# Attention with the value matmuls three steps behind the scores, and W2's low parts formed twice

**Profile.** The page is one execution under the profiler, slowest core; times in us unless marked ns, Lnnn a source line. Parts: engine busy times, 40 slices in busy tenths (PEclk is TensorE's granted clock), DMA queues, the critical chain, the costliest instruction groups (busy, mean ns, idle before and its releaser), DMA issues.

```text
span 1590.4 us, 22898 instructions
## 1 busy us (share of the span) xinstructions
PE 1487.8 (94%) x6972; PEld 1050.1 (66%) x6972; DVE 1237.5 (78%) x2221; ACT 1169.4 (74%) x2302; POOL 275.0 (17%) x233
## 2 busy tenths in 40 slices
PE   8999996899989999999999998998999986999998
PEld 6788884566656656656666665665665654788886
DVE  7977776687977887889788788797788866877776
ACT  5888883378678676786776867867777673888886
POOL 4400002432031030220211203203103021500000
PEclk8999998799999999999999999999999997999999
DMA  2411110132431432424324324243143332311111
GB/s 89 134 34 40 46 38 0 32 36 8 37 42 8 38 31 22 37 14 39 35 14 39 18 29 44 9 37 42 8 38 18 30 37 27 88 41 40 36 36 46
DMA packets 47941, 57.17 MB, mean 36 GB/s; under 512 B 14864, under 2 KB 30914, under 8 KB 45762
## 3 DMA queue, kind: packets, MB, share of 16 engines
q1 hardware_dynamic: 47840, 55.95, 26.8%
HBM read 28.94 MB, written 1.18 MB: 19 GB/s over the span
## 4 chain that ended last, share of the span: by engine, by line
PE 74%; DMA 9%; DVE 7%; issue 5%; ACT 4%; SPq 1%; POOL 0%; DVEq 0%; ACTq 0%; POOLq 0%
PE bank L1194 7%; DMA sums<-raw 7%; PE bank L1121 6%; PE bank L1171 6%; PE bank L1196 6%; PE bank L1195 6%; PE bank L1172 6%; PE bank L1031 5%; PE bank L978 5%; PE bank L1033 5%; PE bank L1032 5%; PE bank L979 5%; PE bank L980 5%; PE bank L1093 4%; PE bank L1098 2%
## 5 line engine op out<-in xcount | busy, mean ns | idle before, releaser
L651 ACT ACTIVATE hbuf<-bank 128x512 f32<-128x512 f32 (+3 forms) x640 | 342.5, 535 | 252.8 <-PE bank L1172 110.3
L904 DVE TENSOR_TENSOR w_hi<-hbuf,w_hi 128x512 fp32r<-128x512 f32 (+3 forms) x640 | 424.9, 665 | 100.2 <-ACT w_hi L653 57.5
L840 DVE TENSOR_REDUCE max_part<-bank 128x1 f32<-128x512 f32 (+3 forms) x640 | 378.5, 602 | 67.6 <-PE bank L1124 39.8
L653 ACT ACTIVATE w_hi<-bank 128x512 fp32r<-128x512 f32 (+3 forms) x640 | 340.2, 532 | 0.0
L573 ACT ACTIVATE hbuf<-bank,b1T 128x512 f32<-128x512 f32 x320 | 225.0, 703 | 57.8 <-PE bank L980 47.5
L1194 PE MATMUL bank<-w_hi,w_lo 128*65 128x512 f32 (+1 forms) x320 | 130.1, 407 | 30.9 <-DVE w_hi L904 29.3
L798 DVE TENSOR_TENSOR q_rows_B<-hbuf,q_cross_B 128x512 fp32r<-128x512 f32 x160 | 115.3, 728 | 52.3 <-ACT q_cross_B L575 51.8
L798 DVE TENSOR_TENSOR k_rows_B<-hbuf,k_cross_B 128x512 fp32r<-128x512 f32 x160 | 115.0, 729 | 44.5 <-ACT k_cross_B L575 44.4
L1121 PE MATMUL bank<-w_lo,w_hi 65*128 65x512 f32 (+2 forms) x320 | 138.9, 448 | 1.1 <-DVE max_part L840 0.5
L1171 PE MATMUL bank<-w_hi,w_lo 67*128 67x512 f32 (+1 forms) x320 | 128.0, 400 | 9.7 <-ACT w_hi L653 6.1
L1194 PE MATMUL bank<-w_hi,v_B 128*65 128x512 f32 (+1 forms) x320 | 124.7, 390 | 12.6 <-DVE w_hi L904 12.5
(11 more groups left out here) (155 smaller groups left out, 2863.6 us busy)
## 6 DMA issues: line engine op xcount, KB each, us to landing
qk_stage<-w_rows SPq DMA_DIRECT2D x64, 256.0 KB, 3.2
qk_stage<-in_L_ffn_W SPq DMA_DIRECT2D x28, 256.0 KB, 2.9
xnT_lo<-w_lo SPq DMA_DIRECT2D x8, 512.0 KB, 8.4
xnT_hi<-w_hi SPq DMA_DIRECT2D x8, 512.0 KB, 10.0
w_lo<-raw SPq DMA_DIRECT2D x32, 128.0 KB, 6.3
k_cross_B<-k_rows_B SPq DMA_DIRECT2D x8, 512.0 KB, 6.2
q_cross_B<-q_rows_B SPq DMA_DIRECT2D x8, 512.0 KB, 7.9
gate<-raw SPq DMA_DIRECT2D x32, 128.0 KB, 6.4
```

What stands on the lines that cost most here:

```text
L651: act.activation(prob[:, n % 2, 0:width], bank[n % 2][:, 0:width], ACT.Exp, scale=SCALE)
L653: act.activation(prob_hi[:, n % 4, 0:width], bank[n % 2][:, 0:width], ACT.Exp, scale=SCALE)\
L840: dve.reduce_max(max_part[:, i, part:part + 1], bank[ring[c % len(ring)]][:, 0:width], axis=AX.X)\
L904: dve.tensor_tensor(prob_lo[:, n % 2, 0:width], prob[:, n % 2, 0:width], prob_hi[:, n % 4, 0:width].bitcast(F32), ALU.subtract).then_inc(p ...
```

**Old kernel.**

| | before |
|---|---|
| time, median of 3 runs | 1590.5 us (1590.42 to 1594.34) |
| the profiled execution | 1592.22 us, span 1590.4 us |
| PE busy (weight loads PEld) | 1487.8 us, 94% (1050.1 us, 66%) |
| DVE busy | 1237.5 us, 78% |
| ACT busy | 1169.4 us, 74% |
| POOL busy | 275.0 us, 17% |
| chain that ended last | PE 74%, DMA 9%, DVE 7%, issue 5%, ACT 4% |
| DMA sums<-raw in that chain | 7% |

**Computes.**

```python
def ffn(x):                                   # 2048 tokens x 128; 2 shared + 8 routed experts, hidden 512
    sh = gelu(einsum('td,sdh->sth', x, sW1) + sb1[:, None, :])
    shared = (einsum('sth,shd->std', sh, sW2) + sb2[:, None, :]).mean(axis=0)
    w = top2_softmax_weights(x @ rW + rb)     # (tokens, 8), two entries not zero
    h = gelu(einsum('td,edh->eth', x, W1) + b1[:, None, :])
    y = einsum('eth,ehd->etd', h, W2) + b2[:, None, :]
    return shared + einsum('te,etd->td', w, y)

def attn(x):                                  # 16 heads of 64, 2048 tokens, causal
    k, v = split((x @ w_kv_down) @ w_kv_up)
    q = x @ w_q
    att = softmax(where(causal, q @ k.T * 64 ** -0.5, -inf))
    return (att @ v) @ w_out

x = x + 0.5 * ffn(layernorm(x))
x = x + attn(layernorm(x))
x = x + 0.5 * ffn(layernorm(x))
```

**Patch.** The value matmuls of a step are issued three steps after its scores, where it was two. The high parts of the probabilities get 6 slots (4 before), the low parts 4 (2 before) and the float32 values 3 (2 before). The new slots lie in the first four of W2's low parts and in the last four tiles of the residual. So W2's low parts are all formed anew for the second FFN (ten loads and ten subtractions where there were four), and these four tiles of the residual are stored to DRAM before the attention and loaded back at its end. The other lags move too: copy 3 to 4, reciprocal 6 to 8, multiplication 12 to 13, projection 14 to 15, return 16 as before. The gap from the reciprocal to the multiplication is thus five steps where it was six.

```diff
--- before.py
+++ after.py
@@ -92,7 +92,8 @@
-    WEIGH_LAG, COPY_LAG, INVERT_LAG, NORM_LAG, PROJECT_LAG, RETURN_LAG = 2, 3, 6, 12, 14, 16
+    WEIGH_LAG, COPY_LAG, INVERT_LAG, NORM_LAG, PROJECT_LAG, RETURN_LAG = 3, 4, 8, 13, 15, 16
+    HI_RING, LO_RING, PROB_RING = 6, 4, 3
     with ExitStack() as ctx:
         def sb(name, shape, dt=F32):
@@ -116,8 +117,8 @@
         w1_lo = sb("w1_lo", [P, ALL, HID], F32R)
         w2_hi = sb("w2_hi", [P, ALL, HT, P], F32R)
         V1 = TILES * (DH + 1)
-        W2_KEPT = ALL - 2 * V1 // HID
-        w2_lo_kept = sb("w2_lo_kept", [P, W2_KEPT, HT, P], F32R)
+        W2_OWN = ALL - 2 * V1 // HID
+        w2_lo_own = sb("w2_lo_own", [P, W2_OWN, HT, P], F32R)
         v_B = sb("v_B", [P, 2 * V1], F32R)
         b1T = sb("b1T", [P, ALL, HT])
         b2T = sb("b2T", [P, ALL])
@@ -153,8 +154,12 @@
         q_rows = {"A": w1_hi_flat[0:DH + 3, 0:T], "B": q_rows_B[:]}
         MAX_AT = {"A": DH + 1, "B": 0}
-        prob_hi = w1_hi_flat[:, T:2 * T].rearrange("p (r c) -> p r c", c=BANK)
-        prob_lo = w1_hi_flat[:, 2 * T:2 * T + 2 * BANK].rearrange("p (r c) -> p r c", c=BANK)
+
+
+        w1_slots = w1_hi_flat[:, T:2 * T + 2 * BANK].rearrange("p (r c) -> p r c", c=BANK)
+        w2_slots = w2_lo_own[:].rearrange("p e h d -> p e (h d)")
+        prob_hi = [w1_slots[:, i, :] for i in range(4)] + [w2_slots[:, i, :] for i in range(2)]
+        prob_lo = [w1_slots[:, 4 + i, :] for i in range(2)] + [w2_slots[:, 2 + i, :] for i in range(2)]
         k_cross = {"A": xnT_lo, "B": sb("k_cross_B", [P, T], F32R)}
         k_rows = {"A": w1_lo_flat[0:DH + 3, 0:T], "B": k_rows_B[:]}
@@ -165,7 +170,7 @@
         v_lo_0 = {"A": w1_lo_flat[:, T + V1:T + 2 * V1].rearrange("p (a d) -> p a d", d=DH + 1),
                   "B": v_B[:, V1:2 * V1].rearrange("p (a d) -> p a d", d=DH + 1)}
         v_stage = hbuf[:, 2:4, :].rearrange("p a (b d) -> p (a b) d", d=DH)
-        prob = hbuf[:, 0:2, :]
+        prob = [hbuf[:, i, :] for i in range(2)] + [resid[:, TILES - GQ:TILES, :].rearrange("p a c -> p (a c)")]
         oT = hbuf[:, 4:4 + GROUPS, :]
         max_part = sb("max_part", [P, TILES, GROUPS])
         max_q = sb("max_q", [P, TILES])
@@ -187,10 +192,13 @@
         w_rows = [nc.dram_tensor(f"w_rows_{f}", [E, T], F32).ap() for f in range(2)]
+
+        resid_rest = nc.dram_tensor("resid_rest", [P, GQ, P], F32).ap()
+
         def w2_lo(e):
-            if e < W2_KEPT:
-                return w2_lo_kept[:, e, :, :]
-            at = (e - W2_KEPT) * HID
+            if e < W2_OWN:
+                return w2_lo_own[:, e, :, :]
+            at = (e - W2_OWN) * HID
             return v_B[:, at:at + HID].rearrange("p (h d) -> p h d", d=P)
         RING = 4
@@ -231,6 +239,7 @@
         w2_hi_ready, w2_lo_ready = sem("w2_hi_ready"), sem("w2_lo_ready")
         w_spread = [sem(f"w_spread_{i}") for i in range(RING)]
         w_stored = sem("w_stored")
+        resid_stored, resid_loaded = sem("resid_stored"), sem("resid_loaded")
         h_split, weighted, ffn_mm, ffn_added = sem("h_split"), sem("weighted"), sem("ffn_mm"), sem("ffn_added")
         gate_mm, gap_ready, gap_exp = sem("gate_mm"), sem("gap_ready"), sem("gap_exp")
         gate_ready, wT_mm, wT_copied = sem("gate_ready"), sem("wT_mm"), sem("wT_copied")
@@ -253,7 +262,7 @@
         CR_GELU, CR_Y, CR_YA, CR_HS = HT, 2, 8, 2 * HT
-        CR_ST, CR_PV, CR_O, CR_MX, CR_OP, CR_PS = 2, 4, 2, 2, 1, 2
+        CR_ST, CR_PV, CR_O, CR_MX, CR_OP, CR_PS = 2, HI_RING, 2, 2, 1, PROB_RING
         UNITS = 2 * GROUPS
         resid_flat = resid[:].rearrange("p a c -> p (a c)")
@@ -281,7 +290,7 @@
                 sp.dma_start(w1_raw(e), sW1[e] if e < S else W1[e - S]).then_inc(w1_loaded[e], 16)
             def load_w2(f, e):
-                n = e if f == 0 else ALL + e - W2_KEPT
+                n = f * ALL + e
                 if n >= 2:
                     sp.wait_ge(w2_lo_ready, n - 2 + 1)
                 src = sW2[e] if e < S else W2[e - S]
@@ -344,6 +353,8 @@
                 sp.dma_start(q_rows[h][at + 1:at + 2, :].bitcast(F32), max_lo[:].bitcast(F32)).then_inc(rows_loaded, 16)
             load_wpair(0)
+            sp.wait_ge(ffn_added, GROUPS)
+            sp.dma_start(resid_rest, resid[:, TILES - GQ:TILES, :]).then_inc(resid_stored, 16)
             duplicate("A", 0)
             max_rows("A", 0)
@@ -382,6 +393,8 @@
                 if last:
                     sp.wait_ge(lo_ready, PIECES * 2 * PAIRS)
                     sp.wait_ge(hi_ready, PIECES * 2 * PAIRS)
+                    for e in range(2):
+                        load_w2(1, e)
                     for e in range(T // HID):
                         load_w1(1, e)
                 spread_inverse(p, 6)
@@ -392,16 +405,20 @@
             for p in range(1, PAIRS - 1):
                 pair_body(p)
             pair_body(PAIRS - 1, last=True)
+            sp.wait_ge(prob_split, 2 * NS * PAIRS + CR_PS)
+            sp.dma_start(resid[:, TILES - GQ:TILES, :], resid_rest).then_inc(resid_loaded, 16)
             spread_inverse(PAIRS, -1)
             for e in range(T // HID, ALL):
                 load_w1(1, e)
-            for e in range(W2_KEPT, W2_KEPT + 2):
-                load_w2(1, e)
-            store_weights(1)
-            for e in range(S, ALL):
+                load_w2(1, e - 2)
+                if e == 5:
+                    store_weights(1)
+                if e >= 5:
+                    spread_weight(1, 0, e - 3)
+            for e in range(ALL - 3, ALL):
+                if e >= ALL - 2:
+                    load_w2(1, e)
                 spread_weight(1, 0, e)
-                if S + 2 <= e < S + 4:
-                    load_w2(1, e - S - 2 + W2_KEPT + 2)
             spread_weights(1)
             for g in range(GROUPS):
                 sp.wait_ge(ffn_added, GROUPS + g + 1)
@@ -469,7 +486,8 @@
             def lo_w2(f, e):
                 pool.wait_ge(w2_loaded[e], 16 * f + 16)
-                pool.wait_ge(w2_hi_ready, e + 1)
+                if f == 0:
+                    pool.wait_ge(w2_hi_ready, e + 1)
                 pool.tensor_tensor(w2_lo(e), w2_raw(e), w2_hi[:, e, :, :].bitcast(F32),
                                    ALU.subtract).then_inc(w2_lo_ready, 1)
@@ -536,11 +554,13 @@
                 split_w1(e)
             rstd(2)
             pool.wait_ge(pv_mm, 2 * NS * PAIRS + CR_PV)
+            lo_w2(1, 0)
             for e in range(T // HID, ALL):
                 split_w1(e)
                 if e == T // HID:
                     second_choice(1)
-            for e in range(W2_KEPT, ALL):
+                lo_w2(1, e - T // HID + 1)
+            for e in range(ALL - T // HID + 1, ALL):
                 lo_w2(1, e)
@@ -647,10 +667,13 @@
                     at = max(GQ * g, j)
                     width = (GQ * g + GQ - at) * P
                     act.wait_ge(st_mm, 2 * NS * p + n + 1)
-                    act.wait_ge(prob_split, 2 * NS * p + n - 2 + 1 + CR_PS)
-                    act.activation(prob[:, n % 2, 0:width], bank[n % 2][:, 0:width], ACT.Exp, scale=SCALE)
-                    act.wait_ge(pv_mm, 2 * NS * p + n - 4 + 1 + CR_PV)
-                    act.activation(prob_hi[:, n % 4, 0:width], bank[n % 2][:, 0:width], ACT.Exp, scale=SCALE)\
+                    if first and n == 2:
+                        act.wait_ge(resid_stored, 16)
+                        act.wait_ge(xn_ready, 2 * GROUPS)
+                    act.wait_ge(prob_split, 2 * NS * p + n - PROB_RING + 1 + CR_PS)
+                    act.activation(prob[(2 * NS * p + n) % PROB_RING][:, 0:width], bank[n % 2][:, 0:width], ACT.Exp, scale=SCALE)
+                    act.wait_ge(pv_mm, 2 * NS * p + n - HI_RING + 1 + CR_PV)
+                    act.activation(prob_hi[(2 * NS * p + n) % HI_RING][:, 0:width], bank[n % 2][:, 0:width], ACT.Exp, scale=SCALE)\
                        .then_inc(exp_done, 1)
                     u = unit_ended(n - COPY_LAG)
                     if u is not None and not (first and u < 0):
@@ -900,9 +923,10 @@
                 g, j = STEPS[n % NS]
                 width = (GQ * g + GQ - max(GQ * g, j)) * P
                 dve.wait_ge(exp_done, 2 * NS * p + n + 1 + CR_ST)
-                dve.wait_ge(pv_mm, 2 * NS * p + n - 2 + 1 + CR_PV)
-                dve.tensor_tensor(prob_lo[:, n % 2, 0:width], prob[:, n % 2, 0:width],
-                                  prob_hi[:, n % 4, 0:width].bitcast(F32), ALU.subtract).then_inc(prob_split, 1)
+                n += 2 * NS * p
+                dve.wait_ge(pv_mm, n - LO_RING + 1 + CR_PV)
+                dve.tensor_tensor(prob_lo[n % LO_RING][:, 0:width], prob[n % PROB_RING][:, 0:width],
+                                  prob_hi[n % HI_RING][:, 0:width].bitcast(F32), ALU.subtract).then_inc(prob_split, 1)
             for g in range(GROUPS):
                 for c in chunks_of(g):
@@ -960,6 +984,7 @@
             apply(2, 2)
             normalise(PAIRS, -1)
             add_projected(PAIRS - 1, GROUPS - 1)
```

(11 more changed lines are left out.)

**Outcome.** Run time went up by 4.0%.

The changed kernel takes 1655.93 us (1654.41 to 1659.44, 4 runs); the kernel before took 1592.42 us beside it. The ratio is 1.0395, 95% interval 1.0375 to 1.0414, so it is slower by about 64 us.

The account below looks back on a forecast made before the run. TensorE was taken to bound the attention, with 38.1 us of idle time to win. 1590.5 us less 20 gained plus 2 for the seam made 1572.5; forecast 1572 us, between 1557 and 1586, faster by over 0.3% at 0.8.

Parts of the forecast that it names:

- that five steps are too few: Attention, reciprocal to multiplication: five steps are 7.0 us against a chain of 8.2, so VectorE stalls 1.2 us in 64 units, 77 us.
- that VectorE's slack absorbs most of it: Attention: VectorE's slack of 167 us absorbs most of the 77 us of stalls; TensorE still gains 20 us of 38.
- that the third step takes most of TensorE's waits away: Attention, value matmuls: 1.4 us more between low part and use removes nearly all of TensorE's 31.1 us wait there.
- That VectorE would no longer wait for free low slots: Attention: VectorE stops waiting for free low slots, 30.2 us in the rows the prediction read.
- That the reciprocal, one step later behind its copy, would lose most of its wait for the sums: Attention, VectorE's reciprocal: one step later behind its copy, it loses most of its 26.4 us wait.
- The sentence on the other side: Attention: 1.2 us stalls hit TensorE through the row maxima's two banks; half of 77 us exposed, 1604 us; slower given 0.08.
- The second FFN: Six more subtractions on GpSimd, 17% busy and ahead of TensorE; residual reload and fuller queue at the seam cost 1 to 2 us.

**Why the prediction was wrong.**

**The cause.** The change left five steps of VectorE's work between the reciprocal of a unit's sums and the multiplication with it, where there were six, and it moved them one or two steps later. The chain between the two (a small DMA of 1.7 us, then a broadcast DMA of 6.3 us) takes 8.2 us at the median of the changed kernel's 48 stalls (one of them behind the attention), 9.2 at most. With the reciprocal put one step earlier and nothing else altered, the changed kernel went from 1655.9 to 1595.2 us; with the broadcast cut to half its bytes and every lag as changed, to 1549.5 us; and in the old kernel, the reciprocal one step later and nothing else cost 33 us (1594.4 to 1627.4). The new slots, the work on W2 and the traffic of the residual, run with all the old lags, cost only 0.44%, about 7 us.

How long VectorE's steps take depends on which steps they are. A pair has eight units, and the timelines give what lies between the reciprocal and the multiplication for each of them, without the wait for the broadcast (us, median over the eight pairs):

| kernel, steps of the two | unit 1 | 2 | 3 | 4 | 5 | 6 | 7 | 8 | wait for the broadcast in the attention |
|---|---|---|---|---|---|---|---|---|---|
| before, 6 to 12 | 8.8 | 8.2 | 8.2 | 14.0 | 11.0 | 9.7 | 8.3 | 11.2 | 6.1 |
| before, 7 to 12 | 8.1 | 6.8 | 6.8 | 12.2 | 8.9 | 7.9 | 6.8 | 10.2 | 46.2 |
| changed, 8 to 13 | 7.1 | 5.6 | 6.4 | 10.5 | 6.6 | 6.2 | 6.4 | 9.5 | 100.2 |
| changed, 8 to 14 | 10.6 | 7.0 | 6.9 | 11.7 | 7.8 | 7.7 | 7.4 | 10.7 | 39.9 |
| changed, 7 to 13 | 8.8 | 7.6 | 7.9 | 13.1 | 9.8 | 8.2 | 8.5 | 11.1 | 21.3 |

Where an entry is under the chain's 8.2 us, VectorE waits for about the difference. The old kernel had no entry under it. In the changed one six units of eight fall below, and the last unit of each head (4 and 8) never waits within the attention. That accounts for 47 of 64 units that stall, and for a step taken away that cost 33 us in one kernel and 60 in the other. The third step isn't the reason: with the value matmuls put back to two steps alone, the entries of units 2 to 8 stay within 0.4 us.

**Right: that five steps are too few.** The prediction found this stall in the rows and priced it at 1.2 us in each of 64 units, 77 us. VectorE's wait rose by 94 us (6.1 to 100.2), in 47 waits of 2.1 us. That the price came so near is in part luck. Five steps were put at 7.0 us with a mean step of 1.4 us, which is 895 us by 640 steps; but the 640 steps fill 1011 us, 1.6 us each, and by that mean five steps would be 7.9 us and the stall only 0.3. No mean tells it: by the medians above, five steps take 5.6 to 7.1 us in the units that stall, and 9.5 or more in the last unit of a head.

**Wrong: that VectorE's slack absorbs most of it.** This is the step that failed. The prediction set 77 us of stalls against 167 us of average slack and let TensorE still gain 20 of its 38 us. Slack elsewhere in the attention is of little help. VectorE takes its work in order, so while it stands at the multiplication the next blocks' low parts stand behind it, and a stall of 3.5 us outlasts the lead that three steps give (TensorE then stood for 3.24 us). The Trainium skill, PSUM — Partial Sum Buffer, section Engine vs sequencer instructions, says that VectorE's queue is strictly first in, first out; the timeline agrees, with the low part starting 0.61 us after the multiplication and not before it. Against the kernel before, VectorE's 94 us of added wait became 38 us of added wait of TensorE (53.0 to 91.3) and 20.6 us more in its matmuls, most of that by the clock. Against the changed kernel with the reciprocal one step earlier, 79 us of added wait (21.3 to 100.2) made the attention 60.5 us longer. So about three quarters of the added wait came through, where the prediction had less than a quarter (18 of 77 us).

**Left out: the clock.** After the stall shown, the granted clock is 0.50 for several microseconds, and the attention's mean fell from 0.99 to 0.97 with the same matmuls, which are busy for 20.6 us more. Cut into stretches of 2 us, the changed attention has 38 with a clock under 0.95 and the one before has 16; busy time times the missing clock is 25.4 us in the first and 10.2 in the second, so the clock accounts for about 15 of the 20.6 us by this estimate. In seven of the eight pairs such a stretch begins within 3 us of the second unit's multiplication, where the stalls are longest (2.2 to 3.5 us); TensorE had stood for 2.3 to 3.2 us just before it. With the third step taken away and TensorE waiting longer for low parts (112.9 us), the mean is 0.95; with the short broadcast it is 1.00. The prediction counted idle time alone, where the loss was half as much again.

**Wrong: that the third step takes most of TensorE's waits away.** It does for the low parts: with six steps restored by the earlier reciprocal they cost 7.4 us where they cost 41.8. But TensorE's waits as a whole were 54.9 us against 53.0 before. VectorE still stalls (43.0 us for the sums, 21.3 us for the broadcast), and a stall that no longer shows at the low parts shows at the next thing TensorE needs from it: 20.5 us at the two banks of the row maxima, none of note before, and 17.7 us on ScalarE's exponentials where it was 7.8. So against the 20 us forecast the third step, with the other lags moved along, gave about 5 us (time over the kernel before: 1.0006 with the earlier reciprocal, 1.0044 with all the old lags), less than the slots and the seam between attention and second FFN cost. With VectorE's stalls gone, by the short broadcast, no more than 1.6 us was left on the low parts and the kernel was 2.7% faster than before: the DMA chain that VectorE waits for, and what it holds up, limited the kernel more than the lag did. That run doesn't say how much of the 2.7% the third step earned, since the old lags weren't run with the short broadcast.

**Two smaller terms.** That VectorE would no longer wait for free low slots was right (33.0 to 0.4 us). That the reciprocal, one step later behind its copy, would lose most of its wait for the sums was wrong: 33.1 us became 25.5.

**The sentence on the other side** had the stalls reach TensorE through the two banks of the row maxima, and came to 1604 us. The sign was right, but the road was another: in the changed kernel the maxima's banks held TensorE for 2.3 us, the low parts for 44.4 and the projection, which waits for the multiplication itself, for 23.0.

**The second FFN**, with its reloads and its six more subtractions on GpSimd, was priced at 1 to 2 us and is 5.5 us longer. In it TensorE stands once for 3.8 us on a low part of W2 that GpSimd forms late:

```profile
PE bank L1055 <- POOL w_lo_own L491: 3.8, 1, 3.8
...
POOL w_hi L497 <- DMA qk_stage<-in_L_ffn_W: 17.8, 3, 16.6
```

GpSimd isn't too busy for it; it stands for 16.6 us before that, waiting for a load of weights. The changed program puts the store of the routing weights among these loads, and the queue that issues them stood 12.5 us at that store, until 1435.95 us; the next load went out at 1438.80. In the kernel before, the loads of W1 were all issued ahead of the store. The wait is as long with the lags altered (4.2 to 4.3 us for TensorE in two such runs). No run moves the store, so this order as the cause is read from the trace and not tested.

**Open.** The old lags with the short broadcast, which would price the third step by itself, weren't run. The multiplication at 14 also put the projection one step behind it, and the cost of the two wasn't separated. About 5 of the 20.6 us by which TensorE is busy for longer in the changed attention aren't accounted for by the clock.

**What to carry to other kernels.**

Between an instruction that starts a DMA chain and the one that needs its end, on the same in-order engine, add up the work of the very steps that lie between them, unit by unit, and not the kernel's average times their number: here five steps were 5.6 to 10.5 us, and six steps, behind one and the same unit, were 8.2 us in one place and 7.0 two steps later. Compare a possible stall with the lead of the consumers behind it in the queue, one at a time; slack summed over the stage doesn't tell what is absorbed. And where a stall leaves TensorE idle for microseconds, add what the lower clock costs afterwards, which here was up to half of the idle time again.

**What was not expected of the hardware.**

The broadcast of one row of 2 KB to 64 partitions, 128 KB in all, takes 6.3 us from issue to landing, and half of it 4.0 us in the run with half a broadcast, while a load of 256 KB of weights from DRAM lands in 3.0 us (medians of the changed kernel). While it runs the 16 DMA engines are 80 to 84% busy and move 26 to 29 GB/s (762 to 766 us of the changed kernel), so they are occupied by it far more than its bytes suggest. What is in flight near it seems to land later: with the half broadcast the 2 KB of sums landed after 2.8 us at the median of the attention where it was 3.3, and VectorE's wait for them fell from 25.5 to 5.8 us.
